# Unread score products behind the banks of maxima: placed until the first product with the values, in place of the first 12 banks

**Profile.** How to read it: one execution, slowest core, us unless ns; L and a number is a source line. 1 busy time by engine, 2 the same in 40 slices (tenths; PEclk the granted TensorE clock), 3 DMA queues, 4 the chain that set the end, 5 groups by cost and what they waited for, 6 DMA issues and landing times.

```text
span 206.6 us, 4389 instructions
## 1 busy us (share of the span) xinstructions
PE 189.4 (92%) x1410; PEld 88.9 (43%) x1410; DVE 165.9 (80%) x681; ACT 130.7 (63%) x259; POOL 87.8 (42%) x209
## 2 busy tenths in 40 slices
PE   6899997799899899999999999999999999969893
PEld 6749423222334234333343434533434433437771
DVE  1427899998999999999999999999999604245374
ACT  5232322654979675887797977888978777131651
POOL 5754010774628643454456345657434625003000
PEclk9999998558999999999999999999999999999998
DMA  5104354212100012320002321000000000000005
GB/s 174 55 15 139 104 175 120 81 62 82 55 2 3 2 58 96 102 69 6 2 0 93 104 81 51 2 7 4 3 2 0 6 2 0 0 3 2 0 25 178
DMA packets 13759, 10.15 MB, mean 49 GB/s; under 512 B 2972, under 2 KB 13468, under 8 KB 13724
## 3 DMA queue, kind: packets, MB, share of 16 engines
q1 hardware_dynamic: 11992, 8.89, 13.5%
q10 hardware_dynamic: 1744, 0.99, 1.7%
HBM read 2.23 MB, written 1.05 MB: 16 GB/s over the span
## 4 chain that ended last, share of the span: by engine, by line
PE 50%; DVE 38%; ACT 4%; issue 3%; DMA 2%; ACTq 0%; POOLq 0%; DVEq 0%; POOL 0%
DVE ps_max L563 25%; PE ps_out L782 11%; PE ps_exp L763 9%; PE ps_max L747 5%; DVE negm L563 4%; PE ps_shared L846 4%; PE ps_exp L730 4%; PE ps_shared L842 3%; DMA wmod_sb<-in_wmod 2%; ACT Pr L395 2%; PE ps_shared L811 2%; DVE rem L622 2%; PE ps_shared L816 2%; PE ps_shared L836 2%; DVE z_sb L614 1%
## 5 line engine op out<-in xcount | busy, mean ns | idle before, releaser
L563 DVE CUSTOM_DVE_ANT_0 ps_max<-ps_max,mask 128x512 f32<-128x512 f32 (+3 forms) x256 | 116.2, 526 | 2.2 <-PE ps_max L747 1.9
L395 ACT ACTIVATE Pr<-ps_exp 128x512 f32<-128x512 f32 x160 | 88.6, 598 | 29.7 <-PE ps_exp L763 27.9
L365 POOL TENSOR_SCALAR_AFFINE_SELECT Pr<-Pr 128x256 f32<-128x256 f32 (+1 forms) x96 | 45.0, 501 | 49.9 <-ACT Pr L395 49.8
L747 PE MATMUL ps_max<-Kst,Qst 64*128 64x128 bf16 (+3 forms) x256 | 55.6, 315 | 4.3 <-DVE negm L563 3.5
L763 PE MATMUL ps_exp<-Qst,Kst 64*128 64x256 bf16 (+3 forms) x256 | 54.5, 312 | 3.2 <-ACT Pr L395 2.7
L782 PE MATMUL ps_out<-Pr,Vst 128*18 128x128 f32 (+3 forms) x512 | 44.1, 438 | 0.0
L563 DVE DVE_READ_ACCUMULATOR2_ANT negm<- 128x1 f32 x256 | 36.0, 141 | 0.0
L763 PEld LDWEIGHTS ps_exp<-Qst,Kst 64*128 64x128 bf16 x256 | 16.3, 95 | 34.4 <-ACT Pr L395 27.5
L747 PEld LDWEIGHTS ps_max<-Kst,Qst 64*128 64x128 bf16 x256 | 17.0, 95 | 32.7 <-DVE negm L563 21.2
L782 PEld LDWEIGHTS ps_out<-Pr,Vst 128*18 128x18 f32 x512 | 10.1, 97 | 15.9 <-issue 13.9
L532 DVE SCALAR_TENSOR_TENSOR fc<-gates,state 128x512 f32<-128x512 f32 x4 | 3.0, 742 | 13.6 <-ACT gates L381 13.6
(11 more groups left out here) (143 smaller groups left out, 211.2 us busy)
## 6 DMA issues: line engine op xcount, KB each, us to landing
Qst<-parts_sb SPq DMA_DIRECT2D x47, 64.0 KB, 2.1
Kst<-parts_sb SPq DMA_DIRECT2D x45, 64.0 KB, 2.1
out<-Pr SPq DMA_DIRECT2D x8, 128.0 KB, 1.8
x_sb<-in_x SPq DMA_DIRECT2D x3, 256.0 KB, 4.5
ffn_wT<-in_ffn SPq DMA_DIRECT2D x1, 512.0 KB, 4.0
wmod_sb<-in_wmod ACTq DMA_DIRECT2D x1, 384.0 KB, 4.8
Qst<-mrow ACTq DMA_DIRECT2D x16, 12.0 KB
w_qkv<-in_wqkv SPq DMA_DIRECT2D x1, 192.0 KB, 3.0
```

Of the source, the lines that this page charges most:

```text
L365: last = nc.gpsimd.affine_select(out=blocks, in_=blocks, compare_op=ALU.is_ge, fill=0.0, base=0, pattern=[[0, blocks.shape[1]], [1, P]], c ...
L395: nc.scalar.activation(Pr[:, g % 2, k], ps_exp[n % 2][:], ACT.Exp, scale=SCALE).then_inc(exp_drained, 1)
L563: last = nc.vector.tensor_tensor_reduce(out=pb[:, c0:c0 + w], in0=pb[:, c0:c0 + w], in1=mask[:, S - w:S], scale=-1.0, scalar=-MASKED, op0= ...
L747: last = nc.tensor.matmul(pb[:, c0:c0 + w], Qst[head_rows(h), b % 2, (h0 + h) // 2, P * i:P * (i + 1)], Kst[head_rows(h), b % 2, (h0 + h) ...
```

**Old kernel.**

- time, median of 3 runs: 207.63 us (207.5 to 209.8)
- profiled execution, its own time: 208.39 us
- its span: 206.6 us
- mean granted clock of TensorE: 0.962
- busy: TensorE / VectorE / ScalarE / GpSimd: 189.4 / 165.9 / 130.7 / 87.8 us
- chain that ended last, by engine: TensorE 50%, VectorE 38%, ScalarE 4%
- the chain's two largest lines: VectorE's maxima (L563) 25%, pv (L782) 11%

**Task.**

```python
h = _layernorm(x) * (1 + ca) + sa
Q, K, V = heads(WQ), heads(WK), heads(WV)            # of h; 16 heads of 8
score = einsum('bhqd,bhkd->bhqk', Q, K) / sqrt(8) + mask   # causal
score = exp(score - max(score, axis=-1))
score = score / sum(score, axis=-1)
out = einsum('bhqk,bhkd->bhqd', score, V) @ WO
x = x + ga * out
h = _layernorm(x) * (1 + cb) + sb
x = x + gb * ffn(h)                                  # ft, it, gt, c = ft*c + it*gt; tanh
```

**Change tried.** The constant of 12 banks goes. A max bank has an unread product behind it until the first pv: up to the first exp (18 banks) each bank, into `ps_exp` as before; from there to the first pv (banks 18 to 31) only the banks whose last strip is of an even head, 7 of the 14, into `ps_out`, which the first pv clears. All in all there are 25 of them in place of 12.

```diff
--- before.py
+++ after.py
@@ -36,7 +36,6 @@
 VW = DK + 1
 CLEARS = 4
 WARM = {"first": 19, "lnT1": 4, "q": 7, "max": 45}
-WARM_BANKS = 12
 
 
 def order(text, first={}):
@@ -89,6 +88,7 @@
 SHARED = ("mod", "mod2", "c0", "ga", "lnT1", "q", "k", "v", "maxT", "outT", "attnT", "wo", "lnT2",
           "gate_f", "gate_i", "gate_c")
 LAST_SHARED = [("last_half0", B - 1), ("last_half1", B - 1)]
+MAXES_TO_EXP, MAXES_TO_PV = ([w[0] for w in PE_ORDER if w[0] in ("max", kind)].index(kind) for kind in ("exp", "pv"))
 SHARED_AT = {w: n for n, w in enumerate([w for w in PE_ORDER if w[0] in SHARED] + LAST_SHARED)}
 
 NORMS = [(kind[-1], b) for kind, b in DVE_ORDER if kind in ("stat1", "stat2")] + [("2", B - 1)]
@@ -747,8 +747,9 @@
                         last = nc.tensor.matmul(pb[:, c0:c0 + w], Qst[head_rows(h), b % 2, (h0 + h) // 2, P * i:P * (i + 1)],
                                                 Kst[head_rows(h), b % 2, (h0 + h) // 2, 0:w], start=True, stop=True)
                     last.then_inc(max_filled, 1)
-                    if n < WARM_BANKS:
-                        nc.tensor.matmul(ps_exp[h % 2][:], Qst[head_rows(h), b % 2, (h0 + h) // 2, 0:P], Kst[head_rows(h), b % 2, (h0 + h) // 2],
+                    spare = ps_exp[h % 2] if n < MAXES_TO_EXP else ps_out
+                    if n < MAXES_TO_PV and (n < MAXES_TO_EXP or h % 2 == 0):
+                        nc.tensor.matmul(spare[:], Qst[head_rows(h), b % 2, (h0 + h) // 2, 0:P], Kst[head_rows(h), b % 2, (h0 + h) // 2],
                                          start=True, stop=True)
                     continue
                 if kind == "exp":
```

**Effect.** The edit saved 0.63% of the run time.

The changed kernel took 206.85 us, the median of 20 runs (205.22 to 208.17), beside 208.65 us (206.59 to 212.61) for 20 new runs of the kernel before: a ratio of 0.9937, with a 95% interval of 0.9908 to 0.9967. A second comparison, on another chip, gave 0.9978 (0.9941 to 1.0016).

The account below looks back on a forecast made before the run. The prediction took VectorE's row maxima to set the pace, except while TensorE is at half clock. It subtracted VectorE's 1.16 us of idle time from 207.63 us for 206.5 us, between 205.5 and 207.7.

Parts of the forecast that it names:

- The bound: Where the change acts, VectorE's row maxima set the pace, except while TensorE is granted half its clock.
- The clock stays up: From 35 to 50 us, 13 added products were expected to keep TensorE's clock up, giving back VectorE's 1.16 us idle.
- The size: VectorE's idle time from 35 to 50 us, 1.16 us, taken whole from 207.63 us, giving 206.5 us.
- Room for the products: In the slow stretch, TensorE's 13.0 us of work becomes 7 to 8 at full clock, leaving room for the spares.
- Carried to the end: VectorE is still full at 100 to 110 us, so the 1.16 us shift was expected to last to the end.
- The other side: Clock falls anyway; 13 products at about 0.55 us, some 7 us, half finding no idle TensorE: about 211 us.

**Why the prediction was right, and where a step of it was not.**

**The main cause.** The change shortens the time that TensorE spends at half clock, 1.2 GHz in place of 2.4, in many of its runs: 9.5 us on record on average over 32 runs, beside 15.0 us over 64 runs of the kernel before. At an equal mean granted clock both kernels take equal times (205.80 and 205.87 us at a clock of 0.983, 207.59 and 207.54 at 0.967). Of the kernel before 25 runs of 64 had a clock of 0.955 or less and took 209.6 us on average; the changed kernel has none there. That gives means of 206.72 and 208.05 us, 1.33 us apart. It is the work of the added products that does it: with 16 columns in place of 512, at the same places, mean and clock were those of the kernel before (208.16 us with a standard error of 0.43, and 0.964).

**The bound: right.** The prediction read that VectorE's maxima set the pace where the change acts, and that TensorE at half clock makes them wait. Eight traces of six kernels agree. With two added products behind each of banks 12 to 31 the traced clock did not fall, and VectorE's lag is counted behind that execution, both from the first maximum. By the 65th maximum the seven others lag 0.79 to 1.83 us, the more the later the clock comes back, from 24.8 to 27.6 us after the first maximum. At half clock the stretch holds, late in it, the product that spreads the attention's gates (2.0 us in the chain of waits) and the first eight products with the values (1.91 us in a trace whose clock was not yet back, 1.03 where it came back at 47.8 us). In those two traces, both of the kernel before, VectorE then waited 1.40 and 0.48 us for a filled bank. So what counts is whether the clock is back in time for them.

**The clock stays up: wrong.** The prediction expected the 13 added products to keep the clock at its full level. This is the step that failed. In both traces of the changed kernel the clock fell, and stayed at half for 10.2 us in place of 13.7. VectorE stood idle 1.07 and 1.03 us from 35 to 50 us, when the prediction had all of the 1.16 us of the traced kernel before given back. With two products behind each of banks 12 to 31 the traced clock did stay up, and VectorE's maxima came 0.79 and 0.85 us earlier than in those two traces: that is the price of the stretch that the change leaves.

**The size: near, by luck.** 1.16 us of idle time were read from one execution and subtracted whole, for 206.5 us; the median came to 206.85. The measured gain of the means, 1.33 us, is near 1.16, but it is made up otherwise, as far as four traces show: little comes back in an execution like the one shown before (idle 1.16 against 1.03 to 1.07 us), and much in those executions whose clock comes back later (2.08 us idle in a second trace of the kernel before, and 0.83 more in a short second stretch at half clock 24 us behind the first). One execution was taken for the kernel, and the granted clock differs from run to run. The base was a draw too: 207.63 us from three runs, where 20 new ones gave a median of 208.65.

**Room for the products: right at full clock.** 13 products were thought to find room in TensorE at full clock. In the trace with two behind each of banks 12 to 31 forty did: at 0.376 us each in the record, VectorE had 0.32 us idle from 35 to 50 us. At half clock one takes 0.631 us; the prediction's words for it were twice as long, which would be 0.75, and its figure 0.55.

**Carried to the end: right for the change.** What VectorE loses by 50 us stays: the first trace of the kernel before is 83 to 88 ns behind the changed one at each sixteenth maximum from the 65th to the last, and 86 ns behind at ScalarE's last operation. It need not hold for every kernel: the 0.9 us that the kernel with two products behind each bank gained in its trace were lost while the stores of the output were issued.

**The other side: it came in part, and was outweighed.** It needed a clock that falls all the same and products that then cost TensorE time which VectorE feels, about 3.5 us of it. The clock fell. VectorE felt the products too: its wait near 40 us, inside the half-clock stretch, was 0.83 us in the three traces with the seven later products (the changed kernel twice, and a kernel with the seven alone) and 0.40 us in both traces of the kernel before. But that is 0.43 us and not 3.5, and the wait near 49 us, 0.48 and 1.40 us in the kernel before, did not come: the clock was back earlier, and the lag was 0.79 to 0.88 us in these three traces, and 0.93 to 1.83 us in four without the work of the seven.

**What stays open.** How much of the earlier return of the clock in those three traces is the products' doing and how much the moment at which the clock happened to fall, which lay 12.0 to 17.0 us after the first maximum in the seven traces. Whether the change also keeps the second stretch away, which cost VectorE 0.8 us at about 72 us in two of the four traces without the work of the seven, far behind the last added product. How the gain is split between the six products ahead of the first exponentials and the seven behind them (means of 207.86 us with the six alone and 207.02 with the seven alone, standard errors 0.42 and 0.24). Where the longest half-clock runs of the kernel before have their time, as no run with a clock under 0.955 was traced. And why the kernel with two products behind each of banks 12 to 31 takes 207.22 us on average, at a mean clock of 0.991, when the changed kernel takes 205.80 at 0.983: its one trace loses 0.9 us while the output's stores are issued, beside a twelfth transfer of instructions that no other kernel's trace has, and the rest is not explained. So a higher clock is not by itself a shorter time.

The Trainium skill, in "TensorE: Matmul & The Clock Gate", Part 1, says that the gate's monitor runs freely and does not start anew with a kernel, so that one kernel meets it at different phases. The traces fit this: in two traces of the kernel before the clock's first fall behind the first maximum came 12.0 and 14.0 us after it, and that kernel's runs had mean clocks from 0.943 to 0.983.

**What to carry to other kernels.**

Read the granted clock of all runs, not of the one that was profiled: where it differs from run to run, the kernel's time is a mixture, and a change that touches the clock changes how often each kind of run comes. When unread products are to hold a clock, see in the trace whether it holds; if it falls all the same, they cost time there, and may still bring it back in time for the work that cannot do without it. And sum the idle time over more than one trace before it is called the gain.

**What the hardware showed that was not expected.**

- The same program, run after run, had 6.9 to 23.9 us at half clock on record, and took 205.3 to 211.4 us with it: 3.95 us between the means at a clock of 0.983 and 0.947, over 15.1 us more at half clock, or 0.26 us for each.
- A short stretch costs more where TensorE is on the path: 3.4 us at half clock from 183.6 us on, in the kernel whose 13 added products had 16 columns, made VectorE wait 3.7 us for TensorE in place of 2.0, while 10.2 us in the middle cost as little as 0.79 us in the changed kernel. The waits of VectorE behind 180 us in that kernel, and then in the changed one:

```profile
DVE x_sb L667 <- PE ps_shared L884: 3.7, 1, 3.7
```

```profile
DVE x_sb L667 <- PE ps_shared L883: 2.0, 1, 2.0
```

- Ahead of the first change of the clock on record, a row can show 1.00 where the durations speak of half clock. In the kernel before the rows from 5 to 13 us show 1.00, yet its seven transposes at 9.56 us took 1.49 us, where the same seven took 0.76 us in another trace; so the start of a run is best read by durations. First a row and the chain of the kernel before, then the chain of the kernel with products of 16 columns:

```profile
5.00:10.00 5.00, 4.14 (x21) 3.77 (x20) 2.45 (x15) 1.02 (x2) 3.74 (x8) 1.00 0.21 69
10.00:13.00 3.00, 3.00 (x8) 1.86 (x8) 0.00 (x0) 0.58 (x2) 3.00 (x7) 1.00 0.00 0
```

```profile
9.56 1.49 PE ps_exp L730 x7
```

```profile
9.16 0.76 PE ps_exp L730 x7
```

- The start alone differs by more than the change brings. VectorE's first maximum began at 20.0 to 22.1 us in the eight traces, though no edit reaches that part: at 20.0 and 20.5 us in the two whose clock is on record at full from 6.4 and 6.1 us on, at 21.9 in the first trace of the changed kernel, which was at half clock from 9.2 to 12.6 us, and at 22.1 in the first of the kernel before, whose record begins at 13.6 us. The first maxima of the kernel with two products behind each bank and of the kernel before:

```profile
L563 DVE CUSTOM_DVE_ANT_0 ps_max<-ps_max,mask x256: 319/503/732, 20.0 to 155.4; 128x384 f32<-128x384 f32 x64, 128x512 f32<-128x512 f32 x32, 128x256 f32<-128x256 f32 x32
```

```profile
L563 DVE CUSTOM_DVE_ANT_0 ps_max<-ps_max,mask x256: 326/503/733, 22.1 to 158.4; 128x384 f32<-128x384 f32 x64, 128x512 f32<-128x512 f32 x32, 128x256 f32<-128x256 f32 x32
```
